# Delta stage of a decoder layer: the second chunk's carried terms from products between the chunks

**Profiler page.** One profiled execution on the slowest core, in us unless ns is written; L12 is line 12 of the kernel. 1 busy time (PEld: TensorE's weight loads), 2 busy tenths in 40 slices (PEclk: granted clock), 3 DMA queues, 4 the chain that ended last, 5 costly groups with the idle time before them and its releaser, 6 DMA issues. The chain is left out here.

```text
span 2890.8 us, 81157 instructions
## 1 busy us (share of the span) xinstructions
PE 2747.5 (95%) x34326; PEld 1720.0 (59%) x34326; DVE 1800.7 (62%) x5068; ACT 1328.8 (46%) x3233; POOL 503.5 (17%) x626
## 2 busy tenths in 40 slices
PE   7999999999999999999999799999999999976999
PEld 3565555555565555556555566666666666643466
DVE  5565555655555565556556437788878877886533
ACT  3343343434334343434334226667666676674131
POOL 1222222122222212122222121021021110200020
PEclk9999999999999999999999799999999999998999
DMA  5010110101101101101100100000000000001341
GB/s 184 24 38 10 31 46 20 39 20 31 34 13 31 35 13 31 46 2 33 44 20 13 60 31 2 13 12 1 13 2 13 12 2 12 1 2 51 139 195 66
DMA packets 96920, 100.05 MB, mean 35 GB/s; under 512 B 38192, under 2 KB 84528, under 8 KB 95408
## 3 DMA queue, kind: packets, MB, share of 16 engines
q1 hardware_dynamic: 96400, 94.33, 10.1%
q0 software_dynamic: 160, 0.52, 0.0%
HBM read 89.99 MB, written 4.85 MB: 33 GB/s over the span
## 5 line engine op out<-in xcount | busy, mean ns | idle before, releaser
L202 PE MATMUL dr_p<-x_t,dr_w_g 128*128 128x512 f32 x1536 | 742.8, 610 | 11.1 <-DMA dr_w_g<-in_w_in 7.7
L1270 ACT ACTIVATE xa_probs<-xa_probs,xa_low 128x256 f32<-128x256 f32 x1024 | 428.2, 498 | 18.6 <-DVE xa_low L1423 16.3
L202 PEld LDWEIGHTS dr_p<-x_t,dr_w_g 128*128 128x128 f32 x1536 | 269.0, 191 | 228.4 <-issue 218.3
L1196 PEld LDWEIGHTS xa_t<-ident,xa_probs 128*128 128x128 f32 x2048 | 227.3, 141 | 160.7 <-ACT xa_probs L1270 96.9
L1196 PE MATMUL xa_t<-ident,xa_probs 128*128 128x128 f32 x2048 | 280.8, 278 | 22.6 <-DVE xa_probs_t L1432 15.6
L636 DVE SCALAR_TENSOR_TENSOR dr_acc<-dr_p,dr_taps,dr_acc 128x510 f32<-128x510 f32 (+2 forms) x384 | 285.3, 743 | 24.7 <-ACT dr_acc L494 16.8
L1423 DVE CUSTOM_DVE_ANT_0 xa_probs<-xa_s,xa_mask 128x256 f32<-128x256 f32 x512 | 211.5, 413 | 100.7 <-PE xa_s L1183 100.7
L1276 ACT ACTIVATE xa_probs_t<-xa_t 128x512 f32<-128x512 f32 x256 | 152.2, 595 | 196.7 <-PE xa_t L1196 196.7
L1432 DVE COPY xa_probs_t<-xa_t 128x512 f32<-128x512 f32 x256 | 176.7, 690 | 88.2 <-PE xa_t L1196 78.3
L1423 DVE CUSTOM_DVE_ANT_0 xa_probs<-xa_s,xa_zeros 128x256 f32<-128x256 f32 x512 | 215.1, 420 | 0.0
L854 POOL TENSOR_TENSOR dr_first<-dr_n_mat,dr_packed 32x256 f32<-32x256 f32 x128 | 92.0, 719 | 505.5 <-DVE dr_n_mat L762 499.9
(11 more groups left out here) (315 smaller groups left out, 4747.8 us busy)
## 6 DMA issues: line engine op xcount, KB each, us to landing
dr_alpha<-alpha_rows SPq DMA_DIRECT2D x64, 254.0 KB
dr_w_g<-in_w_in SPq DMA_DIRECT2D x48, 256.0 KB, 5.9
dr_alpha<-alpha_rows SPq DMA_DIRECT2D x32, 256.0 KB
ff_wide<-in_fw_qkv SPq DMA_DIRECT2D x8, 1024.0 KB, 14.0
x_t<-in_x_t SPq DMA_DIRECT2D x4, 1024.0 KB, 7.2
tokens<-in_x_tok SPq DMA_DIRECT2D x1, 4096.0 KB, 16.0
dr_wo_g<-in_w_out SPq DMA_DIRECT2D x8, 512.0 KB, 3.6
xa_ctx_b<-in_ctx_t SPq DMA_DIRECT2D x8, 512.0 KB, 3.8
```

The lines of the kernel that those rows point to most:

```text
L202: mm = pe.matmul(bank[:, :], w_g[:, k, m, :], x_t[:, k, 2 * S * batch:2 * S * (batch + 1)], start=(k == 0), stop=(k == KC - 1))
L1196: mm = pe.transpose(bank_t[i % 2][:, at:at + P], probs[:, v % 3, i, kind, kt * P:(kt + 1) * P], ident)
L1270: op = act.activation(at, at, ACT.Exp, bias=low[:, v % 3, i, kind:kind + 1], scale=-1.0)
```

**Old kernel.**

- time of the profiled execution: 2892.61 us
- span of its records: 2890.8 us
- TensorE matmul, busy over the span: 2747.5 us (95%)
- VectorE, ScalarE, GpSimd, busy over the span: 1800.7, 1328.8, 503.5 us
- 800 to 1100 us (within the delta stage), TensorE matmul busy: 296.24 us
- the same stretch, VectorE, ScalarE, GpSimd busy: 173.46, 117.23, 61.59 us
- the same stretch, granted TensorE clock: 1.00
- 200 to 1500 us, TensorE waiting for `dr_f_low` ahead of a g step: 16.3 us in 26 waits

**Task.**

```python
def step(Sm, inp):                       # one token; Sm is a 128 x 128 state per value head
    q_t, k_t, v_t, b_t, a_t = inp
    Sm = Sm * a_t[..., None, None]
    kv = jnp.einsum('bhk,bhkv->bhv', k_t, Sm)
    u = (v_t - kv) * b_t[..., None]
    Sm = Sm + k_t[..., None] * u[:, :, None, :]
    o = jnp.einsum('bhk,bhkv->bhv', q_t, Sm)
    return (Sm, o)
...
ctx, _ = gated_delta_rule(query, key, value, beta, alpha)   # 8 sequences, 16 value heads, 256 tokens
```

**Change tried.** The state is no longer made. TensorE now multiplies the keys of the first chunk with the queries and keys of the second one (`across`, two matmuls of 128x256 right behind `products`), VectorE scales these products by the decays into `kq_p` (two operations on 128x512, straight ahead of the transpose that starts the inversion), and the carried terms are these scaled products times u0d. With the state go its two matmuls and its copy on ScalarE, and with the keys' use as a stationary operand by token their two transposes and the copy of `k_tok` on ScalarE. GpSimd's two operations that scaled the queries and keys themselves are gone. `post_carry` moves up to where `post_state` was, and one of the quarters of the second projection moves from ahead of `g_step(1)` to behind it.

```diff
             def turn_tokens():
                 wait(pe, v_ready, 2 * (w + 1))
                 wait(pe, tok_copied, w)
                 wait(pe, y_added, 4 * (w - 1))
-                wait(pe, f64_taken, w)
                 for e in range(2):
                     for j in range(VH):
                         for c in range(NC):
                             at = (j * NC + c) * P
-                            pe.transpose(bank_n[e][:, at:at + P], v_t[:, j, e, c * P:(c + 1) * P], ident)
+                            mm = pe.transpose(bank_n[e][:, at:at + P], v_t[:, j, e, c * P:(c + 1) * P], ident)
+                mm.then_inc(turned, 1)
+
+            def across():
+                wait(pe, f64_taken, w)
                 for e in range(2):
-                    mm = pe.transpose(bank_f[:, e * P:(e + 1) * P], qk[:, par, 1, e, 0:P], ident)
-                mm.then_inc(turned, 1)
+                    mm = pe.matmul(bank_f[:, e * 2 * P:(e + 1) * 2 * P].rearrange("p (m n) -> p m n", m=2),
+                                   qk[:, par, 1, e, 0:P], qk[:, par, :, e, P:2 * P], start=True, stop=True)
+                mm.then_inc(across_done, 1)
...
                 if s == 1:
                     wait(pe, x_started, w + 1)
-                    wait(pe, tok_copied, w + 1)
+                    wait(pe, kq_p_made, w + 1)
...
-            def post_state():
+            def post_carry():
                 wait(pe, u0_made, w)
...
-                    mm = pe.matmul(bank_m[0][:, e * VH * P:(e + 1) * VH * P], k_tok[:, oth, e, :],
-                                   u0d[:, e].rearrange("p j n -> p (j n)"), start=True, stop=True)
-                mm.then_inc(s_done, 1)
-
-            def post_carry():
-                wait(pe, s_copied, w)
-                wait(pe, kq_p_made, w)
-                for e in range(2):
                     for j in range(VH):
                         n = e * VH + j
-                        mm = pe.matmul(bank_m[1][:, n * P:(n + 1) * P], kq_p[:, oth, e, j, 1, :], state[:, e, j, :],
+                        mm = pe.matmul(bank_m[1][:, n * P:(n + 1) * P], kq_p[:, oth, e, j, 1, :], u0d[:, e, j, :],
                                        start=True, stop=True)
                 mm.then_inc(ks_done, 1)
...
             if solve:
                 products()
+                across()
                 turn_tokens()
...
             if solve:
                 f_step(1)
             if post:
-                post_state()
-            if project:
-                proj(1, 1, 3)
+                post_carry()
+            if project:
+                proj(1, 1, 2)
             if solve:
                 g_step(1)
-            if post:
-                post_carry()
-            if project:
-                proj(1, 3, KC)
+            if project:
+                proj(1, 2, KC)
             if solve:
                 f_step(2)
...
-                act.activation(k_tok[:, par].rearrange("p e n -> p (e n)"), bank_f[:, 0:2 * P], ACT.Copy)
...
-            if post:
-                wait(act, s_done, w)
-                act.activation(state[:].rearrange("p e j n -> p (e j n)"), bank_m[0][:, :], ACT.Copy).then_inc(s_copied, 1)
...
                 gamma_ends()
+                wait(v, across_done, w + 1)
+                for e in range(2):
+                    op = v.tensor_tensor(kq_p[:, par, e],
+                                         bank_f[:, e * 2 * P:(e + 1) * 2 * P].rearrange("p (m n) -> p m n", m=2)[:, None].to_broadcast([P, VH, 2, P]),
+                                         decays(e)[:, :, S + 1:SPAN][:, :, None, :].to_broadcast([P, VH, 2, P]), ALU.mult)
+                op.then_inc(kq_p_made, 1)
                 wait(v, y_started, w + 1)
...
-                wait(g, qk_ready, 2 * (w + 1))
-                wait(g, decay_made, 2 * (w + 1))
-                for e in range(2):
-                    op = g.tensor_tensor(kq_p[:, par, e], qk[:, par, :, e, P:2 * P][:, None].to_broadcast([P, VH, 2, P]),
-                                         decays(e)[:, :, S + 1:SPAN][:, :, None, :].to_broadcast([P, VH, 2, P]), ALU.mult)
-                op.then_inc(kq_p_made, 1)
```

More of the change, by code:

```diff
@@ L97, in delta_phase @@
         y_full = a.sb("y_full", [P, 2, 2 * VH * NC, P])
-        k_tok = a.sb("k_tok", [P, 2, 2, P])
         v_tok = a.sb("v_tok", [P, 2, 2, VH, NC, P])
@@ L107, in delta_phase @@
         u0d = a.sb("u0d", [P, 2, VH, P])
-        state = a.sb("state", [P, 2, VH, P])
         r1 = a.sb("r1", [P, 2, VH, P])
@@ L160, in delta_phase @@
         f64_done, f64_taken, g64_done, y64_made = sem("f64_done"), sem("f64_taken"), sem("g64_done"), sem("y64_made")
-        w0_done, u0_made, s_done, s_copied, ks_done, r1_made, w1_done, u1_made = (sem(n) for n in (
-            "w0_done", "u0_made", "s_done", "s_copied", "ks_done", "r1_made", "w1_done", "u1_made"))
+        w0_done, u0_made, across_done, ks_done, r1_made, w1_done, u1_made = (sem(n) for n in (
+            "w0_done", "u0_made", "across_done", "ks_done", "r1_made", "w1_done", "u1_made"))
         o_done, o_squared, den_made, rooted, inverted, o_normed = (sem(n) for n in (
@@ L358, in post_o @@
                                   start=True, stop=False)
-                        mm = pe.matmul(bank_n[e][:, at + P:at + 2 * P], kq_p[:, oth, e, j, 0, :], state[:, e, j, :],
+                        mm = pe.matmul(bank_n[e][:, at + P:at + 2 * P], kq_p[:, oth, e, j, 0, :], u0d[:, e, j, :],
                                        start=False, stop=True)
@@ L858, in pool_slot @@
                     .then_inc(y_started, 1)
-                wait(g, qk_ready, 2 * (w + 1))
-                wait(g, decay_made, 2 * (w + 1))
-                for e in range(2):
-                    op = g.tensor_tensor(kq_p[:, par, e], qk[:, par, :, e, P:2 * P][:, None].to_broadcast([P, VH, 2, P]),
-                                         decays(e)[:, :, S + 1:SPAN][:, :, None, :].to_broadcast([P, VH, 2, P]), ALU.mult)
-                op.then_inc(kq_p_made, 1)
             if solve:
                 wait(g, yx_done, LOW * (w + 1))
-                wait(g, kq_p_made, w + 1)
                 g.tensor_copy(x_half[BLOCK[0], :, 0:TR], yx[BLOCK[0], 1])
```

**After the run.** Change in run time: -0.22%.

The changed kernel takes 2887.36 us against 2892.83 us before (medians of nine runs each, 2877.38 to 2891.33 and 2888.75 to 2897.55), a ratio of 0.9978 with a 95% interval of 0.9969 to 0.9988. That is faster by 5.5 us; the interval goes from 3.5 to 9.0 us.

A forecast was written before the change was run, and what follows sets the result against it. The prediction took TensorE to bound the stage, so a slot costs its list there. Its terms, -6.6 + 0.6 - 1.8, sum to about -8 us: 2884.5 us, with a range of 2878 to 2890 us.

The forecast's parts named there:

- The forecast of 0.22 us a slot: TensorE's list in each slot: two transposes of the keys go, saving 0.22 us, 6.6 us over 30 slots holding all three parts.
- The exchange of matmuls: TensorE's list in a slot: the state's two matmuls go, saving about 0.86 us; `across` comes, costing about 0.86 us.
- VectorE had room: VectorE ahead of the inversion: two added operations, 1.28 us, fit into its 2.37 us idle wait for GpSimd's `yx`.
- The way to a slower kernel that the prediction named: VectorE's additions outrun their idle time and hold `f_step(1)`: 0.5 us lost in each of 32 slots, 16 us, giving 2900 us.
- The other engines' work: ScalarE's copies and GpSimd's scaling, removed by the change, were off the path; no gain was counted for them.
- The first slot's price of 0.6 us: First slot of the delta stage: it pays `across` without losing a state, adding 0.6 us.
- The term of the last slot: Last slot, where nothing hides the chain: 1.84 us from the state's matmuls to the carried ones go, counted as -1.8 us.
- the forecast sum of 8 us: Whole kernel: -6.6 + 0.6 - 1.8, about -8 us, giving 2884.5 us.

**Why the prediction held, and which of its terms was off.**

**The main cause is shown: TensorE's list is shorter by the two transposes of the keys.** The delta stage fills TensorE (in the changed kernel 294.84 of the 300 us from 800 to 1100 us), so a slot costs what stands on its list. It went from 50.05 to 49.83 us. With nothing but the two transposes put back a slot took 50.05 us again, although all else of the change was still in. The forecast of 0.22 us a slot, 6.6 us over 30 slots, was right in size for the steady slots, and it is the largest part of what the change gains.

**The exchange of matmuls is even, as forecast.** The two matmuls of the state left and two matmuls of the same shapes came; the new ones cost 0.87 us, the old ones were put at 0.86 us, and the slot became shorter by the two transposes and by nothing else. With the carried terms moved back to their old place a slot stayed at 49.83 us, so the new order is no part of the gain.

**VectorE had room, as forecast.** It was to take two more operations of 1.28 us in a wait of 2.37 us. They took 1.27 us, and 1.17 us of the wait were left. The way to a slower kernel that the prediction named, VectorE holding up the inversion, did not come about: the transpose that starts the inversion ended 1.1 us before TensorE reached the f step.

**The other engines' work was worth nothing in a slot, as forecast.** ScalarE's busy time fell from 1328.8 to 1300.7 us and GpSimd's from 503.5 to 430.6 us, and with the transposes back the slot was still as long as before.

**The first slot's price of 0.6 us isn't seen.** The first slot, which makes the new products and had no state to lose, was to grow by that much. It took 40.20 to 40.35 us in three traces before, and 40.36 and 38.75 us in two after. The prediction took it for a full list like the others; its time differs by more than the term between runs of one kernel.

**The term of the last slot was mis-sized.** It was put at 1.8 us, for the state's matmuls and copy, which no other work hides there. The mechanism was right, but the term counted the distance up to the carried terms at the clock of one trace and nothing behind them. That distance was 1.84 us in the first trace before and 2.1 us in two others, and the last slot as a whole was about 3 us shorter (29.6 to 29.9 us in three traces before, 26.7 us in two after). With this detour alone put back into the changed kernel, in one execution, the last slot took 29.86 us, 3.1 us more than without it, so the 3 us are its price. The granted clock over the last slot was 0.71 with the detour and 0.74 without: behind the carried terms, too, the work took 0.9 to 1.0 us less.

**The slot ahead of the last differs from run to run.** It took 41.1 to 41.9 us in the three traces before, and 38.3 and 41.0 us in two traces of the changed kernel, at a mean granted clock of 0.75 to 0.76 before and of 0.87 and 0.75 after. Between two executions of one kernel the clock is worth 2.6 us here, so of the 3.3 to 6.4 us by which the last two slots together became shorter, only the 3 us of the last one are shown to come from the change.

**Past the stage the prediction stopped counting.** The last add of the delta stage starts at 1673.2 us before (mean of three traces) and at 1664.2 us after (mean of two): 9.0 us, near the forecast sum of 8 us. That they lie so near is partly luck: beside the 6.6 us of the steady slots, the last two slots gave 4.8 us and the first one 0.7 us, while the slots in which weights are loaded took 1.2 us more and the first slot began 1.8 us later (means of the same traces). Of the 9.0 us 6.4 us are left in the spans of these traces (2892.3 and 2885.9 us). About 2.6 us went in the last 120 us of the cross attention, which the change does not touch: 118.3, 121.5 and 121.5 us in the traces before, 123.0 and 123.1 us after, at a mean granted clock of 0.96, 0.92, 0.92 and 0.90, 0.90, with the same work in it. The unchanged kernel alone spreads over 3.2 us there, so part of this is the clock of the run. Some 1.5 us of it go with the missing detour of the last slot: with that alone put back the stretch took 121.5 us, and with the transposes put back or with the carried terms at their old place it took 123.0 and 122.9 us. That is one run with the detour back, and how the last slot could reach so far is not shown.

**The size of the noise.** A gain of 8 us was forecast, 5.5 us were measured, with 3.5 to 9.0 us as the interval; both stand within it. Among what differs from run to run, besides the clock, are single long slots of the delta stage, in which weights are loaded: beyond the steady slot they added 5.9, 6.1 and 7.1 us in the three traces before, and 9.7 and 5.5 us in the two after.

**What to carry to other kernels.**

Where one engine's list is full, count what is taken from that list and what is put on it, by distances between starts: here the work saved on the two other engines and the earlier start of a result bought nothing in a slot, and two transposes bought 0.22 us of every slot. Where the list runs out, as in the last slot, count the chain, and look at the clock of the work behind it: here a detour of 1.8 to 2.3 us was worth about 3 us. Work moved to another engine is free as long as it goes into a wait that the trace shows there, and ends before the full engine comes to need it. A gain of a few tenths of a per cent is settled by the length of a steady period in the trace, which in most slots repeats to 0.01 us, rather than by whole times that spread over 9 to 14 us.

**What the runs showed of the hardware.**

The granted clock of TensorE depends on more than the code of a stretch: the last 120 us of the cross attention, in which VectorE works for 93.8 us and TensorE waits often, took from 118.3 to 121.5 us in three executions of one and the same kernel, at a mean granted clock of 0.96 and 0.92. The Trainium skill, in Part 1 of "TensorE: Matmul & The Clock Gate", says of the start of a kernel that the number of matmuls that run at the lower clock differs from run to run of the same kernel; these three traces agree for a stretch far behind the start, by the granted clock.

In the long slots TensorE stops in the middle of a g step. Timeline of the changed kernel, a g step of 64 instructions while the weights of the next group are under way:

```profile
973.80 0.32 PE L267 MATMUL dr_g<-dr_yx,dr_f_low 32*32 32x32 f32 x14 [0.63 <-DVE dr_f_low L658]
...
975.54 0.71 PE L267 MATMUL dr_g<-dr_yx,dr_f_low 32*32 32x32 f32 x50 [1.41 <-issue]
```

After 14 instructions it stands still for 1.41 us, waiting for nothing that the profile shows, and the projections behind it run at a lower granted clock (0.83 from 975 to 985 us). The DMA engines are busy for 65% of the time from 965 to 975 us. Such slots are 1.2 to 3.4 us longer than the others, and fall on two or three of the seven changes of group in each trace of either kernel. Which changes these are goes with the slot's length: of the distances between starts, counted from the first, the 7th, 15th and 23rd are long in all three traces before and with the transposes put back (50.05 us a slot), and the 7th and 19th, once also the 27th, in the traces with 49.83 us. What TensorE waits for there was not tried.
